# Second values product moved behind the scores, and three engines' loops written out, in a two-layer mixture-of-experts kernel with paged attention

### What does this kernel compute?

```python
def reference(x, ...):
    # layer 0: a per-batch 32x32 mix, then 8 experts, the best 2 of each token
    x = x + _L0_ffn_ref(_L0_cond_ref(x, itok_B_1_198, L0_cond_weights), ...)
    # layer 1: paged attention with a window of 128, then 2 experts, the best 1 of each token
    x = x + _L1_ffn_ref(_L1_cond_ref(x, Wq, Wk, Wv, Wo, ..., k_blocks, v_blocks, block_tables, kv_lens), ...)
    return x

def _L1_cond_ref(x, ...):                      # 8 query heads, 4 key/value heads of 32
    q, k, v = x @ Wq.T, x @ Wk.T, x @ Wv.T
    q, k = rope(rms(q)), rope(rms(k))
    k_blocks, v_blocks = cache with the new k, v written in
    scores = einsum('bghtd,bgsd->bghts', qg, k_all) * SCALE
    p = softmax(where(allowed, scores, -inf))
    o = einsum('bghts,bgsd->bghtd', p, v_all)
    return o @ Wo.T
```

### What was edited?

Two things. The loops of the projection stage on TensorE, ScalarE and VectorE, and those of the attention on ScalarE and VectorE, are written out step by step, so that every wait is on a constant and nothing branches. In TensorE's attention the second values product moves behind the scores of the step, and the waits that stood ahead of other work for it move to the products themselves: the wait for the first values product (`s4_pv`) from the second group of probability transposes to the second values product, and the wait for the first copy of turned probabilities (`s4_tpc`) from the middle of the scores to the first values product of the next step.

```diff
--- before.py
+++ after.py
@@ -651,7 +651,7 @@
             act.activation(sine[:], sine[:], ACT.Sin).then_inc(s_rope, 1)
             act.activation(cosine[:], cosine[:], ACT.Sin).then_inc(s_rope, 1)
 
-            for st in skewed(act, NT, 4, 2, 6):
+            for st in unrolled(NT, 4, 2, 6):
                 if st.has(1):
                     q = st.slot(1) % 2
                     act.wait_ge(s3_t, st.s + 2)
@@ -689,7 +689,7 @@
                                    bias=mn[k // 2][:, 2 * q + g:2 * q + g + 1], scale=-1.0,
                                    accum_out=sm[k // 2][:, 2 * q + g:2 * q + g + 1]).then_inc(s4_ex, 1)
 
-            for st in skewed(act, NC, 8, 1, 9):
+            for st in unrolled(NC, 8, 1, 9):
                 if st.q % 2 == 1 and st.has(-5):
                     tile, t = 4 * st.turn(-5) + st.slot(-5) // 2, st.slot(-5) // 2 % 2
                     act.wait_ge(s4_pv, BT * (tile + 1))
@@ -871,7 +871,7 @@
                     turn_indices()
 
             pe.wait_ge(s_w, 64)
-            for st in skewed(pe, NT, 4, 2, 6):
+            for st in unrolled(NT, 4, 2, 6):
                 if st.has(0):
                     q = st.q % 2
                     pe.wait_ge(s3_tc, st.s + 1)
@@ -923,10 +923,9 @@
 
             for st in unrolled(NC, 12, 2, 12):
                 if st.has(-3):
-                    if not st.has(0):
-                        pe.wait_ge(s4_tpc, 2 * st.s - 5)
-                    if not st.has(0) and st.slot(-3) % 2 == 0:
-                        pe.wait_ge(s4_wc, (st.s - 3) // 2 - 1)
+                    pe.wait_ge(s4_tpc, 2 * st.s - 5)
+                    if st.slot(-3) % 2 == 0:
+                        wait(pe, s4_wc, (st.s - 3) // 2 - 1)
                     values(st, False)
                 if st.has(2):
                     q = st.slot(2)
@@ -942,8 +941,6 @@
                     pe.wait_ge(s4_pn, st.s - 1)
                     for n, q in enumerate((x, 1 - x)):
                         wait(pe, s4_tpc, 2 * st.s - (4 if n == 0 else 5))
-                        if n == 1 and st.has(-3):
-                            pe.wait_ge(s4_pv, 2 * st.s - 5)
                         for r in range(QR):
                             mm = pe.transpose(tbank[q][0:KP, r * P:r * P + P],
                                               pn[st.slot(-2) % 4][:, q * 512 + r * P:q * 512 + r * P + KP], ident)
@@ -955,11 +952,6 @@
                         mm = pe.matmul(vbank[t][:, D:2 * D], ot[t][:, h * P:h * P + P], wo_sb[:, h * D:h * D + D],
                                        start=(h == 0), stop=(h == 1))
                     mm.then_inc(s4_w, 1)
-                if st.has(-3):
-                    if not st.has(-2):
-                        pe.wait_ge(s4_tpc, 2 * st.s - 4)
-                        pe.wait_ge(s4_pv, 2 * st.s - 5)
-                    values(st, True)
                 if st.has(1):
                     n, x = st.slot(1), st.slot(1) % 2
                     t = n // 2 % 2
@@ -968,16 +960,16 @@
                         pe.wait_ge(s4_qb[t], 16 * (3 * st.turn(1) + n // 4) + 16)
                     wait(pe, s4_ttr, 4 * (st.s + 1))
                     for q in range(2):
-                        if q == 1 and st.has(-2):
-                            pe.wait_ge(s4_tpc, 2 * st.s - 3)
-                            if st.slot(-2) % 2 == 0:
-                                wait(pe, s4_wc, 6 * st.turn(-2) + st.slot(-2) // 2 - 1)
                         for g in range(G):
                             p0 = HD * g
                             mm = pe.matmul(sbank[g // 2][64 * (g % 2):64 * (g % 2) + 64, q * NK:q * NK + NK],
                                            qb[t][p0:p0 + HD, (2 * x + q) * 64:(2 * x + q) * 64 + 64],
                                            kt[x][p0:p0 + HD, q * NK:q * NK + NK], start=True, stop=True)
                     mm.then_inc(s4_s, 1)
+                if st.has(-3):
+                    pe.wait_ge(s4_tpc, 2 * st.s - 4)
+                    pe.wait_ge(s4_pv, 2 * st.s - 5)
+                    values(st, True)
 
             pe.wait_ge(s_exp1, 128)
             pe.wait_ge(s_slot, NG + 2)
@@ -1367,7 +1359,7 @@
                                             scale, ALU.mult)
             link(ins)
             groups = lambda ap: ap.rearrange("p (g h c) -> p g h c", g=3, h=4)
-            for st in skewed(dve, NT, 4, 3, 7, ch, 12):
+            for st in unrolled(NT, 4, 3, 7):
                 heads = lambda ap: ap.rearrange("p (h d) -> p h d", h=NH)
                 q4, q = st.slot(-3), st.slot(-3) % 2
                 if st.has(-2):
@@ -1417,7 +1409,7 @@
             margins = b_small[:, 0:NT]
             link(dve.tensor_tensor(wdiff, wr1[:, D:2 * D], wr1[:, 0:D], ALU.subtract))
             link(dve.memset(counts, 0.0))
-            for st in skewed(dve, NC, 8, 2, 13, ch, 4 + 2 * 4):
+            for st in unrolled(NC, 8, 2, 13):
                 x = st.q % 2
                 if st.has(0):
                     dve.wait_ge(s4_s, st.s + 1)
```

### What did one profiled run look like?

How to read it: one execution, slowest core, us unless ns; L and a number is a source line. 1 busy time by engine, 2 the same in 40 slices (tenths; PEclk the granted TensorE clock), 3 DMA queues, 4 the chain that set the end, 5 groups by cost and what they waited for, 6 DMA issues and landing times.

```text
span 1155.7 us, 27759 instructions
## 1 busy us (share of the span) xinstructions
PE 896.8 (78%) x9102; PEld 696.1 (60%) x9102; DVE 582.0 (50%) x2249; ACT 432.3 (37%) x1342; POOL 419.8 (36%) x453
## 2 busy tenths in 40 slices
PE   4976899964566736767777777777897799999996
PEld 2446678842222314556565555565685699999995
DVE  5257686865477875554444444445465122222221
ACT  1325233321233324544343444444464333333332
POOL 1001755547666533333233333333312133333332
PEclk9987899997688876887777777786688899999998
DMA  7785676656345414332322333233221555555661
GB/s 177 254 274 209 191 206 193 185 142 191 117 145 151 128 59 146 82 91 82 89 80 81 91 91 89 76 87 94 82 77 56 190 200 200 200 190 200 200 197 59
DMA packets 105915, 163.38 MB, mean 141 GB/s; under 512 B 29689, under 2 KB 84523, under 8 KB 100688
## 3 DMA queue, kind: packets, MB, share of 16 engines
q1 hardware_dynamic: 65696, 85.29, 22.7%
q0 software_dynamic: 32960, 68.82, 21.2%
q10 hardware_dynamic: 7152, 7.77, 2.1%
HBM read 151.92 MB, written 41.75 MB: 168 GB/s over the span
## 4 chain that ended last, share of the span: by engine, by line
PE 67%; another core or an unknown queue 10%; DVE 7%; issue 7%; DMA 4%; DVEq 2%; ACT 1%; POOL 1%; POOLq 0%; SPq 0%; ACTq 0%
PE bank L993 10%; PE bank L1004 10%; PE bank L919 8%; PE bank L948 7%; PE bank L853 6%; PE bank L977 5%; PE bank L955 4%; PE bank L845 3%; PE bank L936 3%; DVE work L1402 2%; PE bank L751 2%; PE bank L815 1%; PE bank L861 1%; DMA work<-in_x 1%
## 5 line engine op out<-in xcount | busy, mean ns | idle before, releaser
L948 PE MATMUL bank<-cst,work 128*105 128x128 f32 x512 | 97.6, 328 | 93.2 <-remote 90.4
L948 PEld LDWEIGHTS bank<-cst,work 128*105 128x105 f32 x512 | 76.5, 208 | 103.6 <-issue 103.3
L688 ACT ACTIVATE work<-work 128x164 f32<-128x164 f32 x256 | 107.5, 422 | 79.8 <-DVE work L1430 79.3
L993 PE MATMUL bank<-work,experts 128*128 128x128 f32 x1056 | 130.3, 277 | 0.8 <-ACT work L718 0.8
L1489 DVE TENSOR_TENSOR work<-bank,work 128x512 f32<-128x512 f32 x66 | 45.6, 692 | 166.5 <-ACT work L726 166.5
L993 PEld LDWEIGHTS bank<-work,experts 128*128 128x128 f32 x1056 | 127.1, 194 | 3.1 <-ACT work L718 1.4
L708 ACT ACTIVATE work<-bank 105x512 f32<-105x512 f32 x128 | 75.0, 595 | 138.4 <-remote 81.4
L1004 PE MATMUL bank<-experts,work 128*128 x528 | 124.6, 379 | 0.0
L880 PE MATMUL bank<-wqkv_sb,work 128*128 128x512 f32 x128 | 79.2, 750 | 42.0 <-issue 21.3
L481 POOL DMA_INDIRECT kvring<-in_cache,read_i x44 | 44.1, 1003 | 175.6 <-PE bank L919 148.3
L1004 PEld LDWEIGHTS bank<-experts,work 128*128 128x128 f32 x528 | 95.4, 190 | 10.3
(11 more groups left out here) (255 smaller groups left out, 1697.0 us busy)
## 6 DMA issues: line engine op xcount, KB each, us to landing
experts<-in_fc SPq DMA_DIRECT2D x33, 1024.0 KB
work<-cst SPq DMA_DIRECT2D x128, 82.0 KB
slots_out<-work SPq DMA_DIRECT2D x72, 128.0 KB
work<-in_x SPq DMA_DIRECT2D x64, 128.0 KB, 2.6
work<-slots_in SPq DMA_DIRECT2D x33, 129.0 KB
slots_in<-fill ACTq DMA_DIRECT2D x16, 258.0 KB
y_rows<-rows SPq DMA_DIRECT2D x8, 512.0 KB, 5.9
written_blocks<-kvring POOLq DMA_DIRECT2D x2, 2048.0 KB
```

The source lines that it names most:

```text
L688: act.activation(pr[k][:, g * NK:g * NK + NK], sc[k][:, g * NK:g * NK + NK], ACT.Exp, bias=mn[k // 2][:, 2 * q + g:2 * q + g + 1], scale=-1.0,
L948: mm = pe.transpose(tbank[q][0:KP, r * P:r * P + P], pn[st.slot(-2) % 4][:, q * 512 + r * P:q * 512 + r * P + KP], ident)
L993: mm = pe.matmul(bank[1 + n][:, k * P:k * P + P], fc_s[tile % 2][:, h * H1 + n * 512 + k * P:h * H1 + n * 512 + k * P + P], yst[tile % 2][ ...
```

### How long did it take before?

| | before |
|---|---|
| median of three runs | 1169.05 us (1163.3 to 1172.11) |
| profiled execution | 1157.49 us, its span 1155.7 us |
| TensorE busy | 896.8 us (78%) |
| VectorE, ScalarE, GpSimd busy | 582.0, 432.3, 419.8 us |
| mean granted TensorE clock | 0.855 of full speed |

### Faster or slower?

Change in run time: -9.3%.

The kernel after takes 1051.46 us (median of ten runs, 1047.36 to 1059.36) against 1162.28 us before (ten runs, 1152.87 to 1172.11): a ratio of 0.9068, with a 95% interval of 0.9031 to 0.9104. The two profiled executions, from which all the rows come, differ by 98.5 us (1157.49 and 1058.96).

What follows compares the result with a forecast made beforehand. No engine was taken as busy throughout: VectorE busiest in the projection stage (113 of 162 us), TensorE in the attention (346 of 461). 1169 - 15 (projection) - 40 (attention wait) = 1114 us, range 1062 to 1160.

Steps and rivals of the forecast that it cites:

- The step on the stop itself: Attention: moving TensorE's wait for its first values product fills 1.3 to 2 us of each stop, 40 of 90 us.
- its condition: Attention: if instruction fetch or a GpSimd transfer delays the release, moving the wait hides nothing; total near 1153 us.
- The clock: TensorE's granted clock, 0.78 in the attention: less idle time may also lift it; no size given.
- The step on the projection stage: Projection loop: joint TensorE and VectorE stops every four tiles are the branch back; writing out saves 15 of 21 us.
- The strongest way to the other side: Attention stops only move to the new wait; ScalarE's and VectorE's longer code eats the projection's 15 us; 1170 us.

### Why the forecast had the direction and missed the size

**The main cause.** The gain is that TensorE no longer stops, in the attention, at the wait for its own first values product. GpSimd's indirect gathers of keys and values, two for each pair and one pair to a step, make TensorE's releases late (a release is the semaphore update that tells others of a finished result): before the change TensorE stood 90.4 us in 37 stops of up to 3.6 us between the two groups of probability transposes, and with most of the gathers left out these shrank to 13 waits of 6.2 us in all, with the early wait still in its place. The change takes nothing off GpSimd; it moves the wait to where TensorE has other work first, and the order so that the gathers no longer fall on that product's release. With the change's TensorE part alone, all loops kept, the kernel took 1056.39 us against 1163.72, and with the whole change 1051.46.

**The wait and the order are worth about half each.** With only the wait moved, from the second group of probability transposes to the second values product, the kernel took 1110.61 us against 1163.72. With all of TensorE's waits moved but the second values product still ahead of the scores it took 1116.47; putting that product behind the scores as well gave the 1056.39. In the old order two things stood badly. The second values product came soon after the first, so it still met late releases, 12.7 us in 13 waits; the kernel after has none of these. And the gather, which the second values product releases, started 0.40 us ahead of the key transposes, that is while the first values product of the next step ran; in the new order it starts 0.42 us behind their start, when that product is through. The semaphore times bear this out: the release of the first values product came more than 1 us late in 52 of 64 steps before, in 52 with only the wait moved, in 51 with all waits moved and the old order, and with the new order in none of 63, in the kernel after in 1 of 62. No run moved the gather alone, so how much of the order's half is this shift, and how much the scores that now lie between the two products, is not shown.

**The step on the stop itself was right, and its condition was wrong.** The forecast found the stop at TensorE's wait for its own product and said that moving the wait lets TensorE fill it with transposes, output projection and scores. The stop was there and went. But the forecast also said that moving the wait would hide nothing if a transfer from GpSimd delayed the release, and then only the projection stage's gain would be left, near 1153 us. It is GpSimd that delays it, and moving the wait alone still gave 53 us: TensorE had work to do while the release was late.

**Its size was not.** The forecast added up 40 us for the stop, 15 for the projection stage and nothing for the clock; the two profiles show 67.7 us less idle time and 32.5 us less busy time of TensorE in the attention, and 1.3 us more in the projection stage. The forecast filled 1.3 to 2 us of each stop and counted 40 of the 90.4 us; over 37 stops its own figures come to 48 to 74 us. Measured from the first key transpose to the last output projection, the attention went from 451.5 to 351.3 us, and TensorE's idle time in it from 108.0 to 40.3 us: 67.7 us, not 40. With only the wait moved the idle time fell to 70.2 us, by 37.8, near the 40; from the old order to the new one, with all waits moved, it fell again, from 69.9 to 47.7. The forecast had the release as late after the change as before and filled part of each stop; it had no term for the order making the release punctual. After the change the second values product starts without any wait, and 31.0 us of short stops, of at most 1.1 us each, are all that is left in the values products.

**The clock was left out of the sum.** The forecast said that less idle time may lift the clock and put no number to it. TensorE's busy time in the attention fell from 343.5 to 311.0 us for the same instructions, with the granted clock up from 0.78 to 0.85: 32.5 us, a third of the 100.2 us between the two profiles. The profile before had the sign of it. Eight probability transposes take 1.04 us in one place and 2.02 us in another, the two levels of the clock (2.4 and 1.2 GHz), and behind a stop of 3.08 us ahead of the probability transposes (L948) the scores (L977) take 1.37 us, behind one of 1.99 us 0.79:

```profile
501.05 0.66 PE L948 MATMUL bank<-cst,work 128*105 128x128 f32 x4 [1.99 <-remote]
502.21 0.79 PE L977 MATMUL bank<-work,cosine 32*64 32x164 f32 x16
529.98 0.66 PE L948 MATMUL bank<-cst,work 128*105 128x128 f32 x4 [3.08 <-remote]
531.25 1.37 PE L977 MATMUL bank<-work,cosine 32*64 32x164 f32 x16
536.43 2.02 PE L948 MATMUL bank<-cst,work 128*105 128x128 f32 x8
604.21 1.04 PE L948 MATMUL bank<-cst,work 128*105 128x128 f32 x8
```

With the stops all but gone, in the run without most gathers, the granted clock was 0.96 and the same work took 263.1 us. In this kernel a long stop costs its own length and then slower work behind it, and both belong in the sum. The two do not simply add up, though: with only ScalarE's and VectorE's attention loops written out TensorE was busy for 361.8 us instead of 343.5, at a clock of 0.73, and the attention was 454.7 us long instead of 451.5, with 15.1 us less of idle time. So the third is what stands as busy time, and not a price of the clock that a run has shown.

**The step on the projection stage was wrong.** The forecast took the stop of 3.32 us in every turn of the loop for the branch back, and counted 15 us for writing it out. From the first to the last projection matmul the stage took 144.5 us before and 145.8 us after; the idle time ahead of these matmuls went from 42.0 to 50.1 us. The stops only moved: ScalarE's copy of the turned tile, which stood 50.2 us on a release that the profile puts down to no instruction, now stands 67.9 us on one. The semaphore times show late releases of TensorE here too. The copy's longest wait, 11.5 us before and 13.6 us after, ended 0.02 to 0.03 us behind TensorE's update for the turned tile, and this update came 7.6 and 10.4 us behind the last end shown for the transposes, with GpSimd's gathers and scatters issued meanwhile. Written-out loops change nothing in that. That a stop falls on a loop's seam, under the heading "issue", does not say that removing the seam removes the stop. No run took GpSimd's work out of this stage, so the cause of its stops stays open.

**The loops as such are worth nothing measurable in the attention either.** With only ScalarE's and VectorE's attention loops written out the kernel took 1162.9 us, a ratio of 1.000 (0.9961 to 1.0038).

**The strongest way to the other side did not come.** It was that the stops only move to the new wait and that the written-out code costs more than it saves. Stops do remain behind the move, 31.0 us of them, but in short pieces, and the written-out code brought no loss that can be measured.

**What stays open.** What in a gather delays TensorE's releases. The semaphore times point to GpSimd's issuing (the release of the first values product is late by 1.3, 2.5 and 3.9 us with one, two and three indirect transfers issued meanwhile, and comes while their packets still run), but no run took the transfers away and left the issuing. What the remaining short stops wait for is open too.

### What carries over to other kernels?

When an engine waits for its own earlier result, put that wait directly ahead of the instruction that needs it, and put other work between the two: here one wait that stood ahead of work which did not need it cost 53 us of 1164. If several engines that wait for different results of one engine all go on in the same moment, late releases of that engine are the first thing to suspect, and what other engines start just then (here GpSimd's gathers) is where to look; a run without it tells. Where an instruction releases such a burst, its place in the step decides whose release the burst falls on. A long stop on TensorE is to be counted for its length and for the clock at which the work behind it runs.

### What did the runs show of the hardware that was not expected?

- GpSimd's indirect gathers delay TensorE's releases although TensorE does not wait for them in that moment: without most of them the same 6135 matmuls of the attention took 279.7 us instead of 451.5, with idle time of 16.6 us instead of 108.0. A scatter behind the gathers lengthens the stop: with the scatters moved out the longest went from 3.6 to 2.1 us. VectorE's and ScalarE's recorded updates came within 0.02 us of their ends meanwhile, TensorE's up to 4.4 us behind.
- With the early wait gone, the remaining stops come in small grains, within runs of matmuls that wait for nothing in the program, and in the place shown here while GpSimd issues its transfers (621.63 to 625.39 us). With all waits moved and the old order, the probability transposes came one at a time, some 0.72 us apart (the timeline of TensorE in that run):

```profile
622.45 0.85 PE L945 MATMUL bank<-cst,work 128*105 128x128 f32 x5
623.69 0.34 PE L945 MATMUL bank<-cst,work 128*105 128x128 f32 x1 [0.40 <-issue]
624.42 0.33 PE L945 MATMUL bank<-cst,work 128*105 128x128 f32 x1 [0.39 <-issue]
625.14 0.34 PE L945 MATMUL bank<-cst,work 128*105 128x128 f32 x1 [0.39 <-issue]
```

- Writing out loops, with waits on constants in place of registers, made no measurable difference in either stage: 1162.9 us against 1163.72 for the attention's two loops, and 145.8 us against 144.5 for the projection stage, where all three were written out.
